# Graph attention and mixture-of-experts on eight cores: the order of the first loads, the place of the own-row transposes, and a late wait on the mask

## The chip, the cores and the metric

The kernel runs on the 8 cores of one Trainium2 chip. Every core runs the same program on its own rows; no core waits for another. A run's time is the device time of the slowest core, in microseconds (us). The engines of a core have an instruction queue each and work through it in order: TensorE (PE, matmuls and transposes into PSUM; PEld is its weight load), VectorE (DVE), ScalarE (ACT), GpSimd (POOL), and SyncE (SP), which here only issues the loads and stores. They wait for one another by semaphores.

## What is computed

`x` is 8 batches of 1024 nodes with 128 features, `adj` an 8 x 1024 x 1024 integer adjacency. One graph-attention layer on the layer-normed `x` is added to `x`, then a mixture of eight small expert networks on the layer-normed result is added to that:

```python
h = jnp.einsum('bnd,od->bno', x, W)
e = (h @ a_left)[:, :, None] + (h @ a_right)[:, None, :]
e = jnp.where(e > 0, e, 0.2 * e)
e = jnp.where(adj_matrix == 0, -1e9, e)
alpha = jax.nn.softmax(e, axis=-1)
gnn = jnp.einsum('bij,bjd->bid', alpha, h)
...
x = x + gnn(_layernorm(x), adj, W, a)
x = x + ffn(_layernorm(x), Wr, br, W1, ..., bo)
```

Each core owns 128 of the 1024 nodes (rows of the attention matrix) in all 8 batches, but needs all 1024 nodes of every batch as columns.

## The kernel before

**The attention part** goes through eight stages, one for each batch b. For a batch a core needs `x_t` (all 1024 nodes, 512 KB) and `adj_t` (its 128 adjacency rows, 512 KB). The steps, by engine:

- DVE: `batch_stats` (L569) and `batch_variance` (L576, `n_var`); POOL raises it to the power -1/2 (`rstd`, L350, `n_rstd`). DVE forms the column terms: `node_sums` (L581, dot products of node tiles with `wr_b`, in short "dots"; tiles that DVE leaves out are multiplied by POOL in `weighted`, L341, and summed by DVE in `node_sums_rest`, L596) and then `node_scores` (L621, `r_kept`). The row term is `own_sum` (L581 on `xw_one`; from batch 3 on it comes from own-row products of TensorE) and `own_score` (L613, `l_col`). POOL's `scaled` (L357, `xs`) makes the normed nodes that are later summed up. `weighted` waits for the load of its batch.
- ACT: `non_edges` (L428) turns `adj_t` into `mask`.
- PE: `row_scores` (L830 to L844) transposes the broadcast `r_kept` into PSUM (8 instructions, L840) and adds the mask (2 instructions, L843).
- ACT: `rising` (L437, `slope_part`); DVE: `scores` (L629) and `negate_max` (L634); ACT: `exponentials` (L446, `probs`).
- PE: `transpose_probs` (L857); ACT: `copy_pT` (L421, `probsT`); PE: `attend` (L868); ACT: `copy_attT` (L421, `attT`); PE: `project` (L878); DVE: `residual` (L646), statistics of the result (L650, L654, L658).

The loop index is s. In loop step s, PE does `row_scores(s+1)`, `project(s-1)`, `transpose_probs(s)`, `attend(s)`, and ACT does `exponentials(s)`, `copy_attT(s-1)`, `rising(s+1)`, `copy_pT(s)`, `non_edges(s+2)`. So every engine works on several batches at once, in an order written out by hand. DVE's order in a step s is `scores(s)`, `negate_max(s)`, `own_score(s+1)`, `node_scores(s+1)`, the statistics and the first dots of batch s+2, `residual(s-1)`, one more dot of batch s+2, the statistics of the residual. POOL goes `rstd(b)`, `scaled(b-1)`, `weighted(b+1)`.

**The own rows** (`own`, the core's 128 nodes of all batches, 512 KB) are loaded once. PE transposes five of them (L1001) into banks 6 and 7, ACT copies them to `ownT` (L500, L501), and PE multiplies them in loop step 1 (`own_rows`). The same banks then take `second_scales` (L973: eight transposes that spread a scale vector; it waits for `ownT_ready`), which ACT copies in `copy_s2` (L488, `s_b`). `residual(0)` needs `own` too.

**The loads** all stand in SP's queue. The first 11 of them (up to `w_raw`) wait for nothing; later ones wait for a free slot. `small` holds W, the attention vectors and all small parameters; DVE's first work is the mean of W, and `wr_b`, which the dots need, is made from it. `x0` is loaded in two halves.

**After the attention** PE is the bound: the expert layers run back to back to the end.

Of the kernel before, what the change touches and what calls it, by code (L numbers as in the profile page):

```python
# [8 lines left out]
P = 128  # L9
# [25 lines left out]
L_DVE = 3  # L35


def gat_moe(nc, x_pairs, x_own, adj, smalls, weights, out):
# [3 lines left out]
    B, _, TP, D, _ = x_pairs.shape  # L42
# [10 lines left out]
    with ctx:  # L53
# [228 lines left out]
        @block.sync  # L282
        def _(sp):
            def load_x(b):

                if b >= X_SLOTS:
                    sp.wait_ge(r_raw_ready, b - X_SLOTS + 1)
                    sp.wait_ge(xs_ready, b - X_SLOTS + 1)
                sp.dma_start(x_t[:, b % X_SLOTS], x_pairs[b].rearrange("p t d e -> p (t d e)")).then_inc(x_loaded[b % X_SLOTS], 16)

            def load_adj(b):

                if b >= ADJ_SLOTS:
                    sp.wait_ge(mask_ready, b - ADJ_SLOTS + 1)
                sp.dma_start(adj_t[:, b % ADJ_SLOTS], adj[b]).then_inc(adj_loaded[b % ADJ_SLOTS], 16)

            sp.dma_start(small[:], smalls).then_inc(small_loaded, 16)

            for i, part in enumerate((x_first_loaded, x_loaded[0])):
                pairs = slice(i * TP // 2, (i + 1) * TP // 2)  # L300
                sp.dma_start(x_t[:, 0].rearrange("p (t n) -> p t n", t=TP)[:, pairs],
                             x_pairs[0, :, pairs].rearrange("p t d e -> p t (d e)")).then_inc(part, 16)
            load_adj(0)
            load_x(1)
            load_adj(1)
            sp.dma_start(own[:], x_own).then_inc(own_loaded, 16)
            load_x(2)
            load_adj(2)
            load_x(3)
            sp.dma_start(w_raw[:].rearrange("p w n -> p (w n)"), weights.rearrange("p w e n -> p (w e n)")).then_inc(w_loaded, 16)  # L310
            load_adj(3)
            for b in range(4, B):
                load_x(b)
                load_adj(b)
            sp.wait_ge(y_ready, 1)
            sp.dma_start(out.rearrange("d b f -> d (b f)")[:, half(0)], y_out[:, half(0)]).then_inc(stored, 16)
            for i in range(2):
                sp.wait_ge(y_ready, i + 2)
                sp.dma_start(out.rearrange("d b f -> d (b f)")[:, half(1)][:, quarter(i)], y_out[:, half(1)][:, quarter(i)]).then_inc(stored, 16)
            sp.wait_ge(stored, 48)  # L320
# [98 lines left out]
        def _(act):  # L419
# [75 lines left out]
            non_edges(0)  # L495
            rising(0)
            non_edges(1)

            act.wait_ge(ownT_psum, 1)
            copy(ownT[:, 0:4].rearrange("p b n -> p (b n)"), bank[:, 6])  # L500
            copy(ownT[:, 4:B - L_DVE].rearrange("p b n -> p (b n)"), bank[:, 7, 0:(B - L_DVE - 4) * P]).then_inc(ownT_ready, 1)  # L501
            for s in range(B):
                exponentials(s)
                if s >= 1:
                    copy_attT(s - 1)
                if s + 1 < B:
                    rising(s + 1)
                else:

                    act.wait_ge(bn_step, 8)  # L510
                    relu1(0)
                copy_pT(s, 0)
                copy_pT(s, 1)
                if s == 0:
                    copy_s2(0)
                    copy_s2(1)
                if s + 2 < B:
                    non_edges(s + 2)
                if s in (3, 5):
                    normalise((s - 3) // 2)  # L520
                if s in (4, 6):
                    tokens_hi((s - 4) // 2)
# [36 lines left out]
        def _(dve):  # L559
# [184 lines left out]
            node_scores(0)  # L744
            dve.wait_ge(Wc_ready, 1)
            own_sum(0)
            batch_stats(1)
            own_score(0)
            node_sums(1, range(1))
            batch_variance(1)  # L750
            node_sums(1, range(1, DVE_TILES[1]))
# [75 lines left out]
        def _(pe):  # L827
            mm = nc.tensor.matmul

            def row_scores(b):  # L830

                pe.wait_ge(r_ready, b + 1)
                pe.wait_ge(mask_ready, b + 1)
                if b == 0:
                    pe.wait_ge(neg_ident_ready, 1)

                if b >= 1:
                    pe.wait_ge(score_ready, b)
                for t in range(T):
                    mm(rb[:, t * P:(t + 1) * P], r_kept[:, b % 2, t:t + 1].to_broadcast([P, P]), ident[:], start=(t % 4 == 0),  # L840
                       stop=False, is_transpose=True)
                for h in range(2):
                    last = mm(bank[:, h], neg_ident[:], mask[:, b % 2, half(h)], start=False, stop=True)  # L843
                last.then_inc(rb_psum, 1)  # L844
# [111 lines left out]
            def last_layers3():  # L956
# [6 lines left out]
                for i in range(2):  # L963
                    pe.wait_ge(gate_part, i + 1)
                    mm(last_y_ps[i], w_raw[:, 2, (E - 1) * P:E * P], a2_g[:, LAST % G_SLOTS, quarter(i)], start=False,
                       stop=True).then_inc(y_part, 1)

            def second_scales():

                pe.wait_ge(s2_ready, 1)  # L970
# [24 lines left out]
            keep_warm(6)  # L995

            row_scores(0)

            pe.wait_ge(own_loaded, 16)
            for i in range(B - L_DVE):  # L1000
                last = nc.tensor.transpose(bank[:, 6 + i // 4, (i % 4) * P:(i % 4 + 1) * P], own[:, L_DVE + i], ident[:])  # L1001
            last.then_inc(ownT_psum, 1)
            keep_warm(7)
            for s in range(B):
                if s + 1 < B:
# [7 lines left out]
                    tokens((s - 4) // 2)  # L1013
                transpose_probs(s)
                if s == 0:
                    second_scales()
                if s == 1:
                    own_rows()
# [82 lines left out]
```

## Time and profile before

| | us |
|---|---|
| time before, median of 3 runs | 113.42 (112.48 to 114.2) |
| time of the profiled execution | 112.3 |
| its span on the slowest core (core 6) | 110.3 |
| spans of the eight cores | 106.8 to 110.3 |
| busy on core 6: PE, DVE, ACT, POOL | 93.8, 72.6, 60.9, 49.9 |

The span goes from the first to the last instruction of a core; what lies around it in the profiled execution is 2.0 us. All times below are from the start of the span. In a row of the timeline the first number is the start, the second the duration, then engine, line, operation, tiles (out <- in) and shape, and in brackets, where the engine was idle before, how long and who ended it. A duration that is longer than that of the same instruction elsewhere is time in which the instruction was held up after it had started.

### The profile page before, as it was taken

Reading aid. Unit: us, or ns where it says so; the run is one execution under the profiler, and the core shown is the slowest. Engines: PE = TensorE matmul, PEld = TensorE weight load, DVE = VectorE, ACT = ScalarE, POOL = GpSimd, SP = SyncE. Lnnn points to the kernel's source line nnn. Section 1 sums busy time; section 2 is a strip of 40 time slices with the busy share of each in tenths; the row PEclk is TensorE's granted clock in tenths of the full one; section 3 lists DMA queues with packets and bytes.
Section 4 is the critical chain, followed back from the end, with each engine's and each line's share of the span. In section 5 each row is a group of like instructions: output and inputs, shape, how many; then the busy total and the mean of one; then the engine's idle time right before and its main releaser. Section 6 shows DMA issues by size and latency. Waiting matters only on the chain.

```text
span 110.3 us, 1705 instructions; the slowest of 8 cores (106.8 to 110.3 us)
## 1 busy us (share of the span) xinstructions
PE 93.8 (85%) x520; PEld 70.9 (64%) x524; DVE 72.6 (66%) x251; ACT 60.9 (55%) x101; POOL 49.9 (45%) x51
## 2 busy tenths in 40 slices
PE   4992881989987579859798999999999999999990
PEld 4891571879886368747688987677555454655470
DVE  0294989998999999899999640441645312243371
ACT  4114181998948589948984695789820232322200
POOL 3747457598939689997979830200000000000000
DMA  3899999999893540000000000000000000001002
GB/s 75 184 227 339 316 351 339 303 330 293 315 260 144 199 181 9 3 0 0 3 0 6 0 0 0 0 0 0 0 0 0 6 0 0 0 19 76 0 0 95
DMA packets 3320, 11.23 MB, mean 102 GB/s; under 512 B 368, under 2 KB 752, under 8 KB 3184
## 3 DMA queue, kind: packets, MB, share of 16 engines
q1 hardware_dynamic: 3312, 11.13, 31.8%
q8 instruction: 4, 0.07, 0.2%
q14 instruction: 4, 0.03, 0.1%
HBM read 10.61 MB, written 0.52 MB: 101 GB/s over the span
## 4 chain that ended last, share of the span: by engine, by line
PE 59%; DVE 20%; issue 13%; DMA 4%; ACT 2%; SPq 0%; DVEq 0%; ACTq 0%
PE bank L940 12%; PE bank L945 11%; PE bank L868 7%; PE bank L840 7%; DVE score L629 4%; DMA x_t<-x_pairs 4%; DVE n_stats L569 4%; PE bank L924 4%; DVE y_out L581 4%; PE bank L926 3%; PE bank L925 3%; PE bank L843 2%; PE bank L857 2%; PE bank L984 2%; DVE r_raw L596 1%
## 5 line engine op out<-in xcount | busy, mean ns | idle before, releaser
L477 ACT ACTIVATE a<-bank,bn_t,bn_s 128x512 f32<-128x512 f32 x16 | 12.4, 778 | 17.8 <-PE bank L926 17.8
L868 PE MATMUL bank<-probsT,xs 128*128 128x128 f32 x128 | 16.1, 279 | 2.9 <-ACT probsT L421 2.9
L350 POOL TENSOR_TENSOR n_rstd<-n_var,minus_half 128x8 f32<-128x8 f32 x8 | 13.1, 1638 | 10.2 <-DVE n_var L576 10.2
L868 PEld LDWEIGHTS bank<-probsT,xs 128*128 128x128 f32 x128 | 15.0, 192 | 4.2 <-issue 4.1
L840 PE MATMUL bank<-ident,r_kept 128*128 128x128 f32 x64 | 9.5, 297 | 8.0 <-DVE r_kept L621 6.1
L699 DVE SCALAR_TENSOR_TENSOR a_g<-bank,neg_t,route_b 128x512 f32<-128x512 f32 x9 | 6.8, 751 | 13.7 <-PE bank L940 10.9
L940 PE MATMUL bank<-a,w_raw 128*128 128x512 f32 x30 | 15.4, 595 | 0.0
L357 POOL TENSOR_TENSOR xs<-x_t,n_rstd 128x1024 f32<-128x1024 f32 x8 | 15.3, 1913 | 0.0
L840 PEld LDWEIGHTS bank<-ident,r_kept 128*128 128x128 f32 x64 | 7.5, 147 | 9.6 <-DVE r_kept L621 7.3
L945 PE MATMUL bank<-a_g,w_raw 128*128 128x512 f32 x28 | 13.6, 592 | 0.0
L446 ACT ACTIVATE probs<-score,neg_max 128x1024 f32<-128x1024 f32 x8 | 9.2, 1151 | 7.9 <-DVE neg_max L634 7.9
L569 DVE BATCH_NORM_STATS2 n_stats<-x_t 128x6 f32<-128x256 f32 x32 | 11.2, 410 | 2.7 <-DMA x_t<-x_pairs 2.7
L437 ACT ACTIVATE slope_part<-bank,l_col 128x1024 f32<-128x1024 f32 x8 | 8.9, 1116 | 6.6 <-PE bank L843 6.5
L428 ACT ACTIVATE mask<-adj_t,big 128x1024 bf16<-128x1024 int32 x8 | 9.3, 1157 | 3.0 <-DMA adj_t<-adj 3.0
L924 PE MATMUL bank<-xT_hi,w_hi 128*128 128x512 f32 x16 | 10.5, 657 | 0.0
L629 DVE CUSTOM_DVE_ANT_0 score<-bank,slope_part 128x1024 f32<-128x1024 f32 x8 | 9.7, 1209 | 0.5 <-ACT slope_part L437 0.5
L581 DVE CUSTOM_DVE_ANT_0 y_out<-x_t,wr_b 128x128 f32<-128x128 f32 x40 | 10.0, 284 | 0.0
L421 ACT ACTIVATE probsT<-bank 128x512 f32<-128x512 f32 x16 | 8.6, 594 | 0.0
L848 PE MATMUL bank<-ident 128*128 128x128 f32 x36 | 7.1, 373 | 1.6 <-POOL ident L329 1.6
L857 PE MATMUL bank<-ident,probs 128*128 128x128 f32 x64 | 8.3, 273 | 0.0
L341 POOL TENSOR_TENSOR xw<-x_t,wr_b 128x512 f32<-128x512 f32 x6 | 7.8, 1298 | 1.2 <-DMA x_t<-x_pairs 1.2
L940 PEld LDWEIGHTS bank<-a,w_raw 128*128 128x128 f32 x30 | 5.4, 190 | 4.5 <-issue 3.3
(124 smaller groups left out, 161.7 us busy)
## 6 DMA issues: line engine op xcount, KB each, us to landing
adj_t<-adj SPq DMA_DIRECT2D x8, 512.0 KB, 8.2
x_t<-x_pairs SPq DMA_DIRECT2D x7, 512.0 KB, 8.2
w_raw<-weights SPq DMA_DIRECT2D x1, 1536.0 KB, 17.0
x_t<-x_pairs SPq DMA_DIRECT2D x2, 256.0 KB, 4.4
own<-x_own SPq DMA_DIRECT2D x1, 512.0 KB, 10.7
out_T<-y_out SPq DMA_DIRECT2D x1, 256.0 KB, 2.0
out_T<-y_out SPq DMA_DIRECT2D x2, 128.0 KB, 1.9
small<-smalls SPq DMA_DIRECT2D x1, 117.0 KB, 2.6
```

The costliest lines, as they stand in the source:

```text
L350: tt(n_rstd[:, b % 3], n_var[:, b % 2], minus_half[:, 0:T], ALU.pow).then_inc(n_rstd_ready, 1)
L357: tt(xs[:, b % XS_SLOTS].rearrange("p (t e) d -> p t e d", e=2), pair_view(x_t[:, b % X_SLOTS]), n_rstd[:, b % 3].rearrange("p (t e) -> p ...
L477: nc.scalar.activation(a1[:, k % A1_SLOTS], bank[:, k % 2], ACT.Relu, bias=bn_t[:, e:e + 1], scale=bn_s[:, e:e + 1]).then_inc(a1_ready, 1)
L569: last = v.bn_stats(n_stats[:, b % 2, t], x_t[:, b % X_SLOTS, t * 2 * D:(t + 1) * 2 * D])
L581: return v.tensor_tensor_reduce(products, pair_view(x_t[:, b % X_SLOTS])[:, t // 2, t % 2], weights, 1.0, 0.0, ALU.mult, ALU.add, out)
L629: v.tensor_tensor_reduce(score[:, b % 2], rb, slope_part[:, b % 2], 1.0, -3e38, ALU.add, ALU.max, row_max[:, b % 2:b % 2 + 1]).then_inc(sc ...
L840: mm(rb[:, t * P:(t + 1) * P], r_kept[:, b % 2, t:t + 1].to_broadcast([P, P]), ident[:], start=(t % 4 == 0), stop=False, is_transpose=True)
L857: last = nc.tensor.transpose(bank[:, 2 + h, t * P:(t + 1) * P], probs[:, b % 2, q * P:(q + 1) * P], ident[:])
L868: last = mm(attT_ps, xs[:, b % XS_SLOTS, t], probsT[:, b % 2, t * P:(t + 1) * P], start=(t == 0), stop=(t == T - 1))
L924: mm(bank[:, k % 2], w1_hi[:, cols], xT_hi[:, half(h)], start=True, stop=False)
L940: mm(bank[:, 2 + k % 2], w_raw[:, 1, e * P:(e + 1) * P], a1[:, k % A1_SLOTS], start=True, stop=True).then_inc(z2_ready, 1)
L945: mm(bank[:, 6 + h], w_raw[:, 2, e * P:(e + 1) * P], a2_g[:, k % G_SLOTS], start=False, stop=(k in (E - 1, LAST - 2))).then_inc(y_psum, 1)
```

## The change

The diff does five things. SP issues the first half of `x0`, then `small`, then the second half of `x0`, then x1, adj0, adj1, x2, own, where it issued small, x0 (both halves), adj0, x1, adj1, own, x2; all loads behind these keep their places. PE transposes the own rows (now the function `transpose_own`) in loop step 0 behind `transpose_probs(0)` and right before `second_scales`, no longer before the loop. ACT copies `ownT` in loop step 0 behind `copy_pT(0, 1)` and before `copy_s2`, no longer before the loop. DVE does `own_score(0)` before `batch_stats(1)`, not behind it. And `row_scores` waits for the mask (and for `neg_ident`) between its transposes and its mask matmuls, no longer ahead of the transposes.

```diff
-            sp.dma_start(small[:], smalls).then_inc(small_loaded, 16)
-
             for i, part in enumerate((x_first_loaded, x_loaded[0])):
...
+                if i == 0:
+                    sp.dma_start(small[:], smalls).then_inc(small_loaded, 16)
+            load_x(1)
             load_adj(0)
-            load_x(1)
             load_adj(1)
+            load_x(2)
             sp.dma_start(own[:], x_own).then_inc(own_loaded, 16)
-            load_x(2)
             load_adj(2)
             load_x(3)
...
             non_edges(1)
-
-            act.wait_ge(ownT_psum, 1)
-            copy(ownT[:, 0:4].rearrange("p b n -> p (b n)"), bank[:, 6])
-            copy(ownT[:, 4:B - L_DVE].rearrange("p b n -> p (b n)"), bank[:, 7, 0:(B - L_DVE - 4) * P]).then_inc(ownT_ready, 1)
             for s in range(B):
...
                 copy_pT(s, 1)
                 if s == 0:
+                    act.wait_ge(ownT_psum, 1)
+                    copy(ownT[:, 0:4].rearrange("p b n -> p (b n)"), bank[:, 6])
+                    copy(ownT[:, 4:B - L_DVE].rearrange("p b n -> p (b n)"), bank[:, 7, 0:(B - L_DVE - 4) * P]).then_inc(ownT_ready, 1)
                     copy_s2(0)
...
             own_sum(0)
+            own_score(0)
             batch_stats(1)
-            own_score(0)
...
                 pe.wait_ge(r_ready, b + 1)
-                pe.wait_ge(mask_ready, b + 1)
-                if b == 0:
-                    pe.wait_ge(neg_ident_ready, 1)
...
+                if b == 0:
+                    pe.wait_ge(neg_ident_ready, 1)
+                pe.wait_ge(mask_ready, b + 1)
                 for h in range(2):
                     last = mm(bank[:, h], neg_ident[:], mask[:, b % 2, half(h)], start=False, stop=True)
...
+            def transpose_own():
+
+                pe.wait_ge(own_loaded, 16)
+                for i in range(B - L_DVE):
+                    last = nc.tensor.transpose(bank[:, 6 + i // 4, (i % 4) * P:(i % 4 + 1) * P], own[:, L_DVE + i], ident[:])
+                last.then_inc(ownT_psum, 1)
...
                 transpose_probs(s)
                 if s == 0:
+                    transpose_own()
                     second_scales()
```

(The five transposes that `transpose_own` holds are taken out ahead of `keep_warm(7)`, L999 to L1002.)

SP's queue at the start of the program, one piece of the difference (`-` before, `+` after; `x_t` of 128x512 are the two halves of x0, the `x_t` of 128x1024 are x1 and x2 in this order, `adj_t` adj0 and adj1):

```order
-L297 DMA small<-smalls 128x234
-L301 DMA x_t<-x_pairs 128x512 x2
-L295 DMA adj_t<-adj 128x1024
+L299 DMA x_t<-x_pairs 128x512
+L302 DMA small<-smalls 128x234
+L299 DMA x_t<-x_pairs 128x512
 L289 DMA x_t<-x_pairs 128x1024
-L295 DMA adj_t<-adj 128x1024
-L306 DMA own<-x_own 128x1024
+L295 DMA adj_t<-adj 128x1024 x2
 L289 DMA x_t<-x_pairs 128x1024
+L307 DMA own<-x_own 128x1024
```

`small` moved behind the first half of x0, adj0 behind x1, and own behind x2; x1 and x2 each stand one load of 512 KB earlier.

ACT's queue around loop step 0, one piece of the difference (`a` is the buffer that holds `ownT`, `s_b` the scales of `copy_s2`, `slope_part` is `rising`, `probs` is `exponentials`):

```order
 L428 ACTIVATE mask<-adj_t,big 128x1024
-L421 ACTIVATE a<-bank 128x512
-L421 ACTIVATE a<-bank 128x128
 L446 ACTIVATE probs,row_sum<-score,neg_max 128x1024
 L437 ACTIVATE slope_part<-bank,l_col 128x1024
 L421 ACTIVATE probsT<-bank 128x512 x2
+L421 ACTIVATE a<-bank 128x512
+L421 ACTIVATE a<-bank 128x128
 L421 ACTIVATE s_b<-bank 128x512 x2
 L428 ACTIVATE mask<-adj_t,big 128x1024
```

The two copies moved from ahead of `exponentials(0)` to behind `copy_pT(0, 1)`; behind them stand `copy_s2`, `non_edges(2)` and then `exponentials(1)`.

PE's queue from the first scores to `second_scales`, with the semaphores that it waits for, before:

```order
L840 MATMUL bank<-ident,r_kept 128x128 [waits neg_ident_ready,mask_ready,r_ready]
L840 MATMUL bank<-ident,r_kept 128x128 x7
L843 MATMUL bank<-mask,neg_ident 128x512 x2
L1001 MATMUL bank<-ident,own 128x128 [waits own_loaded]
L1001 MATMUL bank<-ident,own 128x128 x4
L848 MATMUL bank<-ident 128x128 x7
```

and after (line numbers are those of the changed file, L836 and L842 are `row_scores`, L847 `keep_warm`, L856 `transpose_probs`, L971 `transpose_own`, L979 `second_scales`):

```order
L836 MATMUL bank<-ident,r_kept 128x128 [waits r_ready]
L836 MATMUL bank<-ident,r_kept 128x128 x7
L842 MATMUL bank<-mask,neg_ident 128x512 [waits mask_ready,neg_ident_ready]
L842 MATMUL bank<-mask,neg_ident 128x512
L847 MATMUL bank<-ident 128x128 x7
...
L856 MATMUL bank<-ident,probs 128x128 [waits p_ready]
L856 MATMUL bank<-ident,probs 128x128 x7
L971 MATMUL bank<-ident,own 128x128 [waits own_loaded]
L971 MATMUL bank<-ident,own 128x128 x4
L979 MATMUL bank<-ident,bn_s 128x128 [waits ownT_ready,s2_ready]
```

The own-row transposes moved one loop step down, next to the instruction that waits for ACT's copy of their result; the wait for the mask moved behind the eight transposes of `r_kept`.

## Rows read from the trace of the kernel before

**Rows 1.** The head of the profile page, all cores.
```profile
span 110.3 us, 1705 instructions; the slowest of 8 cores (106.8 to 110.3 us)
```

**Rows 2.** Timeline of core 6, 0 to 22 us: who was released by which load.
```profile
3.35 0.29 DVE L733 BATCH_NORM_STATS2 W_stats<-small 128x6 f32<-128x128 f32 x1 [3.35 <-DMA small<-smalls]
5.47 1.44 DVE L569 BATCH_NORM_STATS2 n_stats<-x_t 128x6 f32<-128x256 f32 x4 [1.28 <-DMA x_t<-x_pairs]
9.36 1.15 ACT L428 ACTIVATE mask<-adj_t,big 128x1024 bf16<-128x1024 int32 x1 [3.04 <-DMA adj_t<-adj]
10.79 1.41 DVE L569 BATCH_NORM_STATS2 n_stats<-x_t 128x6 f32<-128x256 f32 x4 [1.47 <-DMA x_t<-x_pairs]
14.21 0.77 PE L1001 MATMUL bank<-ident,own 128*128 128x128 f32 x5 [0.81 <-DMA own<-x_own]
15.45 1.30 POOL L341 TENSOR_TENSOR xw<-x_t,wr_b 128x512 f32<-128x512 f32 x1 [1.19 <-DMA x_t<-x_pairs]
```

**Rows 3.** The same timeline: DVE, POOL and ACT around x2's arrival.
```profile
12.11 0.14 DVE L613 TENSOR_TENSOR l_col<-l_raw,n_rstd 128x1 f32<-128x1 f32 x1
16.71 1.94 POOL L357 TENSOR_TENSOR xs<-x_t,n_rstd 128x1024 f32<-128x1024 f32 x1
16.94 1.73 DVE L613 TENSOR_TENSOR l_col<-l_raw,n_rstd 128x1 f32<-128x1 f32 x1
18.59 0.15 DVE L621 SCALAR_TENSOR_TENSOR r_kept<-r_raw,n_rstd 128x8 f32<-128x8 f32 x1
18.84 1.15 ACT L446 ACTIVATE probs<-score,neg_max 128x1024 f32<-128x1024 f32 x1 [2.59 <-DVE neg_max L634]
```

**Rows 4.** Timeline of core 6, 15 to 27 us: work behind which own rows now go.
```profile
15.50 0.76 ACT L421 ACTIVATE a<-bank 128x512 f32<-128x512 f32 x2
21.07 1.04 PE L973 MATMUL bank<-ident,bn_s 128*128 128x128 f32 x8
...
22.32 1.10 ACT L421 ACTIVATE s_b<-bank 128x512 f32<-128x512 f32 x2
26.41 0.35 DVE L646 SCALAR_TENSOR_TENSOR x<-bank,row_rcp,own 128x128 f32<-128x128 f32 x1 [0.28 <-issue]
```

**Rows 5.** Timeline of core 6, 26 to 36 us: DVE and POOL in the third stage.
```profile
26.67 0.28 DVE L581 CUSTOM_DVE_ANT_0 y_out<-x_t,wr_b 128x128 f32<-128x128 f32 x1
27.36 1.91 POOL L357 TENSOR_TENSOR xs<-x_t,n_rstd 128x1024 f32<-128x1024 f32 x1
27.76 1.19 DVE L629 CUSTOM_DVE_ANT_0 score<-bank,slope_part 128x1024 f32<-128x1024 f32 x1
29.23 1.29 POOL L341 TENSOR_TENSOR xw<-x_t,wr_b 128x512 f32<-128x512 f32 x1
29.25 1.29 DVE L613 TENSOR_TENSOR l_col<-l_raw,n_rstd 128x1 f32<-128x1 f32 x1
30.46 0.15 DVE L621 SCALAR_TENSOR_TENSOR r_kept<-r_raw,n_rstd 128x8 f32<-128x8 f32 x1
35.74 1.21 DVE L629 CUSTOM_DVE_ANT_0 score<-bank,slope_part 128x1024 f32<-128x1024 f32 x1
```

**Rows 6.** Timeline of core 0, 12 to 19 us: POOL and DVE.
```profile
12.98 1.64 POOL L350 TENSOR_TENSOR n_rstd<-n_var,minus_half 128x8 f32<-128x8 f32 x1 [0.64 <-DVE n_var L576]
18.45 0.70 DVE L581 CUSTOM_DVE_ANT_0 y_out<-x_t,wr_b 128x128 f32<-128x128 f32 x1
```

**Rows 7.** Timelines of core 3 and of core 4: POOL's release by x2.
```profile
17.21 1.29 POOL L341 TENSOR_TENSOR xw<-x_t,wr_b 128x512 f32<-128x512 f32 x1 [3.66 <-DMA x_t<-x_pairs]
14.76 1.30 POOL L341 TENSOR_TENSOR xw<-x_t,wr_b 128x512 f32<-128x512 f32 x1 [0.76 <-DMA x_t<-x_pairs]
```

**Rows 8.** Timeline of core 6, PE: eight transposes of r_kept in two stages.
```profile
10.61 1.94 PE L840 MATMUL bank<-ident,r_kept 128*128 128x128 f32 x8 [1.94 <-issue]
18.80 1.09 PE L840 MATMUL bank<-ident,r_kept 128*128 128x128 f32 x8 [2.26 <-DVE r_kept L621]
```

**Rows 9.** Stretches of core 3: busy time (count) by engine, PEclk, DMA share, GB/s.
```profile
14.00:16.00 2.00, 2.00 (x12) 2.00 (x11) 1.00 (x7) 1.21 (x4) 0.00 (x0) 0.50 0.85 268
```

More of the change, by code:

```diff
@@ L997, in _ @@
             row_scores(0)
[L999 to L1002, printed above, removed]
             keep_warm(7)
```

## The prediction

> **What bounds the kernel now.** I read the head of the page first: the slowest core spans 110.3 us, the fastest 106.8 [rows 1], and the program is the same on all. The chain that ended last says the rest: from the expert layers on it is TensorE back to back, so that part is of fixed length; before it, the chain runs mostly through VectorE, with pieces in which VectorE waits. A change in the first 20 us therefore counts for as much as it moves the stages behind it. On core 6 the `scores` of the fourth batch start at 35.74 [rows 5], and what follows has the same length on all cores, to about 0.2 us; I follow the change up to `r_kept` of batch 3, at 30.46 [rows 5], and carry the shift to the end.
>
> Next I read the timeline of core 6 for who waits for a load. Loads arrive in the order of issue: `small` 3.35, first half of x0 5.47, adj0 9.36, x1 10.79, own 14.21, x2 15.45 [rows 2]. Of these x2 counts most. POOL's `weighted(2)` starts the moment x2 is there, `scaled(0)` follows at 16.71 and runs 1.94. DVE's `own_score(1)` (`l_col`), 0.14 long when POOL is still at 12.11, starts at 16.94 and takes 1.73: it ends when `scaled(0)` ends. Behind it stand `r_kept(1)` at 18.59 and, through `negate_max`, `exponentials(0)` at 18.84, for which ACT had idled 2.59 [rows 3]. So x2's arrival W sets the first stages: `exponentials(0)` starts at W + 3.39.
>
> The hold-up is a rule of the chip that the rows show: a DVE instruction with two operands in SBUF stands still while POOL works on SBUF tensors. Core 0 shows it for a dot: 0.70 there [rows 6], 0.28 without POOL beside it [rows 5]. The Trainium skill, SBUF — State Buffer, section "Who interferes with whom", states it: a DVE instruction with two SBUF inputs and a GpSimd instruction that reads SBUF exclude each other, whoever comes second is blocked until the other has ended. By that rule the trace agrees (1.73 for 0.14, and 0.70 for 0.28). Its consequence here is worked out below from the rows alone, and speaks against the change.
>
> **The change part by part, on core 6.**
>
> *x2 before own.* Both are 512 KB, so x2 should land where own did, 14.21 for 15.45 [rows 2]: **-1.24** at `exponentials(0)`, `r_kept(1)` and the second scores. That holds if POOL is free by 14.21; its `rstd(1)` follows x1, which moves from 10.79 to about adj0's 9.36. It holds also if DVE is held by `scaled(0)` again: the first scores would have to end before x2 arrives for DVE to slip through, and nothing moves them that far (next item). Bounds: 0 (bandwidth, not order, sets x2) and -1.24; I take -1.24, since arrivals follow the order of issue.
>
> *x1 before adj0, mask awaited late, `own_score(0)` early.* adj0 lands at x1's 10.79, its mask takes 1.15 [rows 2] and is done at 11.94. PE's eight transposes, which began at 10.61 and took 1.94 [rows 8], now run while the mask is made, so the mask matmuls start at about 11.95, and before at 12.55 (10.61 + 1.94). The first scores come about 0.5 earlier. Worth nothing: they are followed by the wait for POOL, which x2 sets. If that cover were gone it would be worth 0.5; if adj0 came 2 us later still, it would begin to cost.
>
> *Small behind the first half of x0.* Its arrival moves from 3.35 to between 3.35 and 5.47 [rows 2]. DVE must centre W (three short instructions of 0.3 each, an estimate from the 0.29 of the first [rows 2]) before the statistics of x0, which start at 5.47. So nothing is lost up to 4.6, and 0.9 at worst. On core 6 that hides under x2. On core 0 it does not (below). I take **+0.3** of 0 to 0.9.
>
> *Own rows in loop step 0.* PE's five transposes take 0.77 [rows 2] and lie under ACT's `copy_pT`. ACT's two copies take 0.76; they ran at 15.50, when ACT had nothing to do [rows 4]. Now they stand between `copy_pT(0, 1)` and `copy_s2`, and `second_scales` on PE, which ran at 21.07 beside `copy_pT`, cannot begin until they are done. `copy_s2` needs its first half (half of 1.04, 0.52 [rows 4]) and two hand-overs between engines (0.15 each, an estimate; `r_kept(1)` ends at 18.74 [rows 3] and PE starts at 18.80 [rows 8]). So `copy_s2`, started at 22.32 with no gap before it, is late by 0.76 + 0.52 + 0.3 = **1.6**; bounds 0.76 (PE's part hidden) and 2.1 (all of it waited for). Queued behind it on ACT: `non_edges(2)`, `exponentials(1)`, `copy_attT(0)`; for the last waits `project(0)`, for that `residual(0)`, which came at 26.41 after only 0.28 of idle time [rows 4]. ACT had no slack, so `residual(0)` is 1.6 late.
>
> *What DVE meets there.* In the shifted time scale (-1.24) POOL's `scaled(2)` runs from 26.12 to 28.03 and `weighted(4)` from 27.99 to 29.28 (27.36 + 1.91 and 29.23 + 1.29 [rows 5]). They depend on work ahead of `residual(0)` and are not late. `residual(0)` now starts at 26.41 - 1.24 + 1.6 = 26.77, the dot behind it at about 27.0, inside `scaled(2)`. Before, it started at 26.67, 0.7 ahead of `scaled(2)` [rows 5]. It is held until 28.03 and ends at about 28.2; in the shifted scale it would have ended at 25.64. So the third scores are late by **2.55** instead of 1.6. Without the rule they would be 1.6 late.
>
> *What it gives back.* `own_score(3)` waited 1.29 at 29.25, for `weighted(4)` [rows 5]. Now it comes at 28.01 + 2.55 = 30.56, when `weighted(4)` is long over, and takes 0.14 to 0.16: **-1.13**.
>
> Sum at `r_kept(3)` of core 6: -1.24 + 2.55 - 1.13 = **+0.2**. With the dot not held up: -0.8. What follows repeats as before, 0.2 later.
>
> *Which core is slowest.* On core 0 POOL's `rstd(1)` ends only at 12.98 + 1.64 = 14.62 [rows 6], so W is 14.62 there and not x2's arrival: 0.4 later than on core 6. Since all cores now meet the same hold-ups, the one with the latest W is the slowest: +0.2 + 0.4, and 0.3 for `small`: 110.3 + 0.9 = 111.2 span, 113.2 with the 2.0 around it (112.3 - 110.3). The median shown, 113.42, is 1.1 above the profiled execution. In it x2 came between 14.76 and 17.21 [rows 7] on the cores, and a late x2 is what would make another execution slower. The change puts x2 earlier, in a place that is closer packed. I let 0.4 of the 1.1 stand: **113.6**.
>
> **The rivals.**
>
> *Faster: DVE slips past POOL.* If the first scores, `own_sum(1)` and `own_score(1)` end before `weighted(2)` starts, DVE loses at most its 1.3 and not the 1.94 of `scaled(0)` as well: some 1.5 to 1.9 more gain, and with -1.24 and the second hold-up unchanged 111 to 112; with the dot slipping through too, 110.5. For it: x1 comes 1.4 earlier. Against it: the mask is not ready before 11.94, `rising` and the scores take 1.1 and 1.2 behind it, so they end near 15, and x2 would have to come later than that. It decides at W above 15.2.
>
> *Slower: PE's clock.* `row_scores(1)` took 1.09 on core 6 and `row_scores(0)` 1.94 [rows 8]; the second is the 1.2 GHz level, the first 2.4. On core 3 the granted clock was 0.50 in the whole stretch 14 to 16 [rows 9], after a gap without matmuls. Before, the own-row transposes at 14.21 and the warm-up matmuls behind them shortened PE's gap ahead of `r_kept(1)`; now the warm-up ends near 14.6 and the gap lasts until 17.4. If the clock falls, the transposes of `r_kept(1)` cost 0.85 more, those of `probs(0)` and `second_scales` as much again each, the own rows 0.5: 3 us, of which 1.0 is the dot's wait anyway: +1.5 to +2, 115 to 115.7. The Trainium skill, TensorE: Matmul & The Clock Gate, section "HAM oscillation — how this bites in real kernels", tells of this: a PE that idles falls back to the low level, and the next burst starts slow.
>
> *Slower: x2 does not move.* If its arrival is set by bandwidth and its neighbours, the 1.24 is not gained and the insertion still costs: 113.6 + 1.24, 114.9, and 115.5 with `small` at its worst.
>
> **How the numbers follow.** The forecast case, 112.3 to 114.9 with 113.6 as its middle: 0.60. DVE slips past POOL (110.5 to 112.3): 0.13, half of it over 2% faster. PE's clock (114.6 to 116.5): 0.18, over half of it over 2% slower. x2 does not move (114.5 to 116): 0.09, a third of it over 2% slower. 2%, about what a measurement of this kernel can tell from no change, is 2.3 us: under 111.15 is faster, over 115.7 slower. That gives 0.06 faster, 0.14 slower, 0.80 within. The range 112.0 to 115.7 leaves out about 0.1 below and 0.1 above.
>
> **What would show it.** In the profile after: POOL's `weighted(2)` waits for x2 at 13.4 to 14.6 on all cores, own lands last of the early loads. `l_col(1)` is long (over 1.3) on nearly every core. Between ACT's two copies of `ownT` and `copy_s2` there is a gap of about 0.8, and `residual(0)` waits for `project`, about 1.6. The dot behind it is long (over 1). `l_col(3)` is short. The spans of the cores lie closer together. Wrong would be: a short `l_col(1)` on the slowest core (the first rival), granted clock 0.50 between 17 and 22 on it (the second), x2 at 15 or later (the third), or `small` later than 5.5.

## The result, and the profile after

The changed kernel took **114.56 us**, the median of 11 runs (113.58 to 115.01); the kernel before, on the same chip, 112.58 (112.46 to 114.2). The ratio is **1.0133** [1.0099, 1.0167]: 1.3% slower, 1.5 us. The ratios here and below compare only executions outside the chip's second, slower state, with 95% intervals in brackets, so this one is not the quotient of the two medians (1.018), and executions of 127.51 us (experiment 2) and 325.17 us (experiment 5) are not in theirs. The 113.42 shown ahead of the prediction was high for the kernel before by 0.8.

The head and the clock line of the page after (40 slices of 2.8 us), core 6:

```profile
span 112.3 us, 1705 instructions; the slowest of 8 cores (107.0 to 112.3 us)
PEclk9999998599999999999999999999999999999999
```

The slowest core is core 6 again and its span is 2.0 longer [rows 1]. Its TensorE was granted the low level in slices 7 and 8 (the digits 8 and 5): 0.50 from about 19 to 22 us. Spans and clocks of all cores of this execution:

```profile
core 0: 110.5 us, clock 1.000
core 1: 110.2 us, clock 1.000
core 2: 110.9 us, clock 0.985
core 3: 109.7 us, clock 0.984
core 4: 110.8 us, clock 0.985
core 5: 109.8 us, clock 1.000
core 6: 112.3 us, clock 0.985
core 7: 107.0 us, clock 1.000
```

Seven cores lie within 2.6 us of one another. The eighth, core 7, is 2.7 below the next: there DVE slipped past POOL. Without it the cores lie closer together than before (106.8 to 110.3, [rows 1]), at a higher level; over all eight the spread grew from 3.5 to 5.3.

**The loads**, timeline of core 6 of the changed kernel, 0 to 16 us (start, duration, engine, line, operation, tiles and shape; idle time before and who ended it). It answers to [rows 2, 3]:

```profile
5.11 0.29 DVE L732 BATCH_NORM_STATS2 W_stats<-small 128x6 f32<-128x128 f32 x1 [5.11 <-DMA small<-smalls]
11.34 1.15 ACT L428 ACTIVATE mask<-adj_t,big 128x1024 bf16<-128x1024 int32 x1 [3.26 <-DMA adj_t<-adj]
14.41 1.23 DVE L628 CUSTOM_DVE_ANT_0 score<-bank,slope_part 128x1024 f32<-128x1024 f32 x1 [1.44 <-ACT slope_part L437]
14.81 1.29 POOL L341 TENSOR_TENSOR xw<-x_t,wr_b 128x512 f32<-128x512 f32 x1 [1.63 <-DMA x_t<-x_pairs]
15.56 0.70 DVE L580 CUSTOM_DVE_ANT_0 xw_one<-x_t,Wc_views 128x128 f32<-128x128 f32 x1
16.06 1.95 POOL L357 TENSOR_TENSOR xs<-x_t,n_rstd 128x1024 f32<-128x1024 f32 x1
16.30 1.73 DVE L612 TENSOR_TENSOR l_col<-l_raw,n_rstd 128x1 f32<-128x1 f32 x1
17.95 0.15 DVE L620 SCALAR_TENSOR_TENSOR r_kept<-r_raw,n_rstd 128x8 f32<-128x8 f32 x1
18.20 1.15 ACT L446 ACTIVATE probs<-score,neg_max 128x1024 f32<-128x1024 f32 x1 [2.79 <-DVE neg_max L633]
```

x2 lands at 14.81 and no longer at 15.45. `own_score(1)` (`l_col`) is 1.73 long again and ends with `scaled(0)` (`xs`), so `r_kept(1)` and `exponentials(0)` (`probs`) move by exactly the same 0.64.

**The own rows in loop step 0**, timeline of core 6, PE and ACT; it answers to [rows 4, 8]:

```profile
18.16 1.25 PE L836 MATMUL bank<-ident,r_kept 128*128 128x128 f32 x8 [3.38 <-DVE r_kept L620]
20.05 1.92 PE L856 MATMUL bank<-ident,probs 128*128 128x128 f32 x8
21.76 1.00 PE L971 MATMUL bank<-ident,own 128*128 128x128 f32 x5
23.71 1.06 PE L979 MATMUL bank<-ident,bn_s 128*128 128x128 f32 x8 [0.95 <-ACT a L421]
...
22.80 0.77 ACT L421 ACTIVATE a<-bank 128x512 f32<-128x512 f32 x2 [0.20 <-PE bank L971]
24.37 1.08 ACT L421 ACTIVATE s_b<-bank 128x512 f32<-128x512 f32 x2 [0.80 <-PE bank L979]
```

The same rows of core 0, whose clock stayed at 1.000:

```profile
17.22 1.09 PE L836 MATMUL bank<-ident,r_kept 128*128 128x128 f32 x8 [3.10 <-DVE r_kept L620]
18.58 1.07 PE L856 MATMUL bank<-ident,probs 128*128 128x128 f32 x8
19.49 0.71 PE L971 MATMUL bank<-ident,own 128*128 128x128 f32 x5
...
17.27 1.15 ACT L446 ACTIVATE probs<-score,neg_max 128x1024 f32<-128x1024 f32 x1 [2.51 <-DVE neg_max L633]
22.33 1.09 ACT L421 ACTIVATE s_b<-bank 128x512 f32<-128x512 f32 x2 [0.80 <-PE bank L979]
```

From `exponentials(0)` to `copy_s2` (`s_b`) core 6 took 3.48 before (22.32 - 18.84, [rows 3, 4]). Now core 0 takes 5.06 and core 6 6.17. The first difference, 1.58, is the insertion itself, with the 0.80 in which ACT waits for `second_scales`. The other 1.11 stands where core 6's TensorE is slower: `transpose_probs(0)` 1.92 for 1.07, own rows 1.00 for 0.71, 0.16 at `r_kept(1)`, 1.30 together, most of which ACT waits for. That the slow transposes are what costs the 1.11 is tested in experiment 3.

**What DVE meets**, core 6, DVE and POOL in the third stage; it answers to [rows 5]:

```profile
26.72 1.90 POOL L357 TENSOR_TENSOR xs<-x_t,n_rstd 128x1024 f32<-128x1024 f32 x1
28.44 0.35 DVE L645 SCALAR_TENSOR_TENSOR x<-bank,row_rcp,own 128x128 f32<-128x128 f32 x1 [2.97 <-issue]
28.57 1.30 POOL L341 TENSOR_TENSOR xw<-x_t,wr_b 128x512 f32<-128x512 f32 x1
28.71 1.31 DVE L580 CUSTOM_DVE_ANT_0 y_out<-x_t,wr_b 128x128 f32<-128x128 f32 x1
32.32 0.16 DVE L612 TENSOR_TENSOR l_col<-l_raw,n_rstd 128x1 f32<-128x1 f32 x1
32.43 0.17 DVE L620 SCALAR_TENSOR_TENSOR r_kept<-r_raw,n_rstd 128x8 f32<-128x8 f32 x1
37.72 1.21 DVE L628 CUSTOM_DVE_ANT_0 score<-bank,slope_part 128x1024 f32<-128x1024 f32 x1
```

The account on core 6, against [rows 3 to 5]: -0.64 up to `exponentials(0)`; +2.67 from there to `residual(0)` (26.41 to 28.44 is +2.03); +1.04 at the dot behind it; -1.13 at `own_score(3)`, short now. `r_kept(3)` is 1.97 late. From the fourth scores to the end of the span it is 74.6 in both (110.3 - 35.74 and 112.3 - 37.72), so the 2.0 arrives unchanged.

### The profile page after: what moved, and what is told of

It reads as the page before. It is cut to its first block, busy times and chain, and to the rows that moved or that the text cites. A ratio compares the mean times of both kernels' runs of the same rounds, so it can differ in the third digit from the quotient of the medians.

```text
span 112.3 us, 1705 instructions; the slowest of 8 cores (107.0 to 112.3 us)
## 1 busy us (share of the span) xinstructions
PE 94.5 (84%) x520; PEld 72.2 (64%) x524; DVE 71.8 (64%) x251; ACT 61.2 (55%) x101; POOL 49.9 (44%) x51
## 4 chain that ended last, share of the span: by engine, by line
PE 55%; DVE 16%; issue 13%; DMA 8%; ACT 4%; SPq 1%; DVEq 0%; ACTq 0%
PE bank L939 12%; PE bank L944 11%; DMA adj_t<-adj 8%; PE bank L867 5%; DVE score L628 4%; PE bank L836 4%; PE bank L923 4%; PE bank L925 3%; PE bank L924 3%; DVE y_out L580 3%; DVE n_stats L568 2%; PE bank L856 2%; PE bank L842 2%; PE bank L990 1%; DVE r_raw L595 1%
## 5 line engine op out<-in xcount | busy, mean ns | idle before, releaser
L836 PE MATMUL bank<-ident,r_kept 128*128 128x128 f32 x64 | 9.6, 299 | 6.7 <-DVE r_kept L620 6.7
L836 PEld LDWEIGHTS bank<-ident,r_kept 128*128 128x128 f32 x64 | 7.7, 148 | 7.9 <-DVE r_kept L620 7.8
L580 DVE CUSTOM_DVE_ANT_0 y_out<-x_t,wr_b 128x128 f32<-128x128 f32 x40 | 11.0, 311 | 0.0
L856 PE MATMUL bank<-ident,probs 128*128 128x128 f32 x64 | 9.2, 291 | 0.0
L847 PE MATMUL bank<-ident 128*128 128x128 f32 x36 | 7.1, 372 | 1.6 <-POOL ident L329 1.6
L856 PEld LDWEIGHTS bank<-ident,probs 128*128 128x128 f32 x64 | 8.1, 152 | 0.5 <-ACT probs L446 0.3
```

Source lines behind the costliest of these rows:

```text
L580: return v.tensor_tensor_reduce(products, pair_view(x_t[:, b % X_SLOTS])[:, t // 2, t % 2], weights, 1.0, 0.0, ALU.mult, ALU.add, out)
L856: last = nc.tensor.transpose(bank[:, 2 + h, t * P:(t + 1) * P], probs[:, b % 2, q * P:(q + 1) * P], ident[:])
```

## The experiments

All ratios are to the kernel before, timed on the same chip in the same session; its medians were 112.4, 112.7 and 112.6 in the three sessions.

**1. Own rows back ahead of the loop, new load order kept.**

```diff
             non_edges(1)
+            act.wait_ge(ownT_psum, 1)
+            copy(ownT[:, 0:4]...)
+            copy(ownT[:, 4:B - L_DVE]...).then_inc(ownT_ready, 1)
             for s in range(B):
...
             keep_warm(7)
+            transpose_own()
```

(and both taken out of loop step 0)

> The changed kernel with the own-row transposes back ahead of the loop (behind the warm-up matmuls) and ACT's two copies ahead of exponentials(0); loads in the changed order. Theory 1 (the own rows in loop step 0 are what costs: copies 0.77, second_scales 1.06 no longer beside copy_pT, then the dot held up): residual(0) comes 1.5 to 2.5 earlier relative to x2's arrival, r_kept(3) 1.5 earlier, and the time falls to 112.5 to 113.2, ratio to the kernel before 0.998 to 1.006. Theory 2 (the loads are what costs: small or adj0 too late): the time stays at 114 to 114.6, ratio 1.013. Theory 3 (TensorE's clock): own rows arrive at 15 to 17, so PE still idles before r_kept(1); little change, 113.8 to 114.5.

Measured: 112.32 us, ratio **0.9942** [0.9892, 0.9992]. This is a little below theory 1's range. The own-row transposes stand behind the warm-up matmuls here, and stood ahead of them in the kernel before. What is left of the change (the load order, the later wait on the mask, `own_score(0)` early) gains about 0.6%, with 0.1 to 1.1 inside the interval; the place of the own rows costs 1.9% and turns it into a loss.

**2. The own rows in loop step 0 alone, old load order**: experiment 1's edit the other way round, in the kernel before.

> The kernel before with only the own rows moved: PE's five transposes and ACT's two copies in loop step 0, loads in the old order. Theory 1: the insertion alone costs 1.4 to 2.0 at r_kept(3) on a core where DVE was held by POOL's scaled(0), up to 2.5 on the others, and nothing is gained on x2, so the time is 113.8 to 115, ratio 1.012 to 1.022, the same as the changed kernel or slower. Theory 2 (the loads cost): ratio 1.000 to 1.004.

Measured: 115.12 us, ratio **1.0227** [1.0151, 1.0303]. The insertion costs 2.3% here and 1.9% by experiment 1, which the intervals do not tell apart. The slowest core of the profiled execution, core 4, span 113.0; PE and ACT:

```profile
18.60 1.97 PE L839 MATMUL bank<-ident,r_kept 128*128 128x128 f32 x8 [3.17 <-DVE r_kept L620]
21.21 1.91 PE L856 MATMUL bank<-ident,probs 128*128 128x128 f32 x8
22.92 1.27 PE L971 MATMUL bank<-ident,own 128*128 128x128 f32 x5
25.80 1.09 ACT L421 ACTIVATE s_b<-bank 128x512 f32<-128x512 f32 x2 [0.80 <-PE bank L979]
```

All three bursts of TensorE run at the low level (granted 0.50 from 18 to 24). Whether the clock is the cause of time or only goes with it, the next run decides.

**3. TensorE's clock held.** The changed kernel with more warm-up matmuls behind `row_scores(0)`:

```diff
             row_scores(0)
-            keep_warm(7)
+            keep_warm(18)
```

> The changed kernel with keep_warm(18) for keep_warm(7) behind row_scores(0): TensorE's dummy matmuls, which ended at 14.8 on core 6 of the changed kernel (13.06 + 1.72), now go on for about 2.7 us more (22 records of 0.12), to about 17.5, 0.7 before r_kept(1) at 18.16. Theory 1 (the clock is part of the loss: the gap of 3.4 us before r_kept(1) lets it fall, and then the transposes of probs(0) take 1.92 for 1.07 and the own rows 1.00 for 0.71): all cores show r_kept(1) in 1.09, probs(0) in 1.07, own rows in 0.71 to 0.77; residual(0) on the slowest core comes about 1.2 us earlier; ratio to the kernel before 1.002 to 1.008. Theory 2 (the loss is ACT's inserted copies and the dot behind weighted(4); the clock only chooses which core is the slowest): at most 0.3 us, ratio 1.010 to 1.015. Theory 3 (the clock falls all the same, whatever runs before): the same long transposes on one or two cores and no change in the time.

Measured: 112.86 us, ratio **1.0032** [1.0, 1.0063], the first theory's range. PE on core 4, the slowest with core 5 (both 111.2):

```profile
13.62 4.18 PE L847 MATMUL bank<-ident 128*128 128x128 f32 x36
18.09 1.09 PE L836 MATMUL bank<-ident,r_kept 128*128 128x128 f32 x8 [0.28 <-DVE r_kept L620]
19.44 1.07 PE L856 MATMUL bank<-ident,probs 128*128 128x128 f32 x8
20.35 0.71 PE L971 MATMUL bank<-ident,own 128*128 128x128 f32 x5
```

In 11 runs of the changed kernel, 61 of the 88 spans had a mean clock under 0.99; they averaged 111.3 us, the other 27 109.7. In 12 runs of this one a single span of 96 had (0.985, 112.4 us), and all 96 averaged 110.2. `residual(0)` on core 4 came at 27.25, on core 6 of the changed kernel at 28.44. So the clock costs about 1.0% of the time of the changed kernel. The Trainium skill, TensorE: Matmul & The Clock Gate, section "HAM oscillation — how this bites in real kernels", has the same pattern for a matmul kernel that waits for loads: each burst behind a wait starts slow. The traces agree with it in part: with the wait filled, `transpose_probs(0)` takes 1.07 for 1.92; but on core 6 of the changed kernel the burst behind the wait began at the high level (granted 0.97 from 18 to 19) and fell to the low one only then.

**4. The clock held, and the own rows early**: experiment 1 with `keep_warm(11)`.

> The changed kernel with the own-row transposes and copies back ahead of the loop (0.9942 alone) and keep_warm(11) for keep_warm(7). With the changed kernel at 1.0133 and the one that only holds TensorE's clock at 1.0032, this run divides the price of the inserted own rows into its two parts. Theory 1 (two parts of about 1 per cent each: the clock, and ACT's and TensorE's place in loop step 0): with the clock held in both, moving the own rows early still gains 0.8 to 1.2 per cent on 1.0032, ratio 0.990 to 0.995, and cores whose own rows arrive before 15 show no low clock. Rival (it is all clock: with the clock held it does not matter where the own rows stand): 0.999 to 1.006.

Measured: 111.69 us, ratio **0.9917** [0.9878, 0.9957]. Against experiment 3, with the clock held in both, the place of the own rows costs 1.15%: what is left of the insertion when TensorE runs at full speed (in the rows of core 0, the 1.58 in ACT's queue; the dot behind `residual(0)` took 1.17 there). The rival is out. Against experiment 1, holding the clock gains 0.25% where the own rows stand early, which the intervals do not tell from nothing. So of the 1.9% about 1.15 is the place itself, and the rest goes with the clock, which seems dearer at the new place; the intervals are too wide to show that.

**5. Own before x2 again**, the rest as changed:

```diff
-            load_x(2)
             sp.dma_start(own[:], x_own).then_inc(own_loaded, 16)
+            load_x(2)
```

> The changed kernel with own loaded before x2 again, as before the change; all else as changed. Theory 1 (order of issue sets the arrival, and x2 sets the stage): weighted(2) begins 0.6 to 1.3 later, near 15.5 on core 6, and since the inserted own rows keep their cost the kernel is slower than the changed one by as much: ratio to the kernel before 1.017 to 1.025. Rival (bandwidth sets x2, or the own load's late place costs something itself): within 0.3 us of the changed kernel, ratio 1.010 to 1.016.

Measured: 115.49 us (median of six runs), ratio **1.0244** [1.0204, 1.0285]. The same edit was run once more for its profile:

> The changed kernel with own loaded before x2, a second time, for its profile (timed before: 1.0244). Theory 1 (order of issue sets the arrival): weighted(2) begins at 14.8 to 16 on all cores, 0.6 to 2 later than in the changed kernel (13.1 to 14.9), own arrives before it; on cores where x2 comes late enough DVE slips past POOL (l_col(1) 0.16 near 14.6), on the others r_kept(1) comes at 17.5 to 19, and with the inserted own rows the slowest core ends 1 to 1.5 later. Rival: weighted(2) begins as in the changed kernel and the loss lies elsewhere.

Measured: 115.4 us of two runs (1.0251 [1.0144, 1.0358]). POOL's `weighted(2)` starts at 14.82 to 16.93 on the eight cores, in the changed kernel at 13.06 to 14.90. The slowest core, core 2, span 114.1 (POOL, DVE, PE):

```profile
16.63 1.29 POOL L341 TENSOR_TENSOR xw<-x_t,wr_b 128x512 f32<-128x512 f32 x1 [3.32 <-DMA x_t<-x_pairs]
18.11 1.73 DVE L612 TENSOR_TENSOR l_col<-l_raw,n_rstd 128x1 f32<-128x1 f32 x1
19.97 1.97 PE L836 MATMUL bank<-ident,r_kept 128*128 128x128 f32 x8 [3.98 <-DVE r_kept L620]
```

Order of issue does set x2's arrival, and x2 before own is worth 1.1% in this kernel. Part of that may again be the clock: on this core TensorE stood idle for 3.98 ahead of `r_kept(1)`, and the eight transposes took 1.97 for 1.09. No run separates it.

**6. `small` first again**, the rest as changed:

```diff
+            sp.dma_start(small[:], smalls).then_inc(small_loaded, 16)
             for i, part in enumerate((x_first_loaded, x_loaded[0])):
...
-                if i == 0:
-                    sp.dma_start(small[:], smalls).then_inc(small_loaded, 16)
```

> The changed kernel with small issued first again, ahead of both halves of x0; all else as changed. Theory 1: small's lateness (5.1 for 3.35) hides under x2's arrival; the time stays within 0.4 of the changed kernel, ratio 1.010 to 1.016. Theory 2 (the late small costs): r_kept(0) and all behind it 0.4 to 0.9 earlier, 113.6 to 114.0, ratio 1.005 to 1.009.

Measured: 114.03 us, ratio **1.0143** [1.0089, 1.0196]: no difference from the changed kernel that can be seen. `small` lands at 2.90 to 3.49 here, in the changed kernel at 4.49 to 5.59; if that costs anything it is little, though 0.3 us would lie inside the interval.

**7. POOL's order: `scaled(0)` ahead of `weighted(2)`** in the changed kernel, so that `scaled(0)` does not queue behind x2:

```diff
-            weighted(2)
             scaled(0)
+            weighted(2)
```

> The changed kernel with one more swap on POOL: scaled(0) ahead of weighted(2), so that the 1.9 us of scaled(0) run while x2 is still on its way. Theory 1 (DVE's own_sum(1) and own_score(1) wait for POOL's SBUF work, not for x2 itself): POOL is through with both at about max(rstd(1) end + 1.9, x2) + 1.3, 16.2 to 16.5 for 17.0 to 18.0, so r_kept(1) comes 1.0 to 1.5 earlier, the time is 113.0 to 113.6, ratio 1.000 to 1.006. Theory 2 (DVE waits for x2 or for its own work): r_kept(1) and the time unchanged, ratio 1.013.

Measured: 113.16 us, ratio **1.0049** [1.0013, 1.0084], 0.8% below the changed kernel. DVE on core 3 (its `scaled(0)` ran from 13.34 to 15.24):

```profile
15.29 1.35 DVE L580 CUSTOM_DVE_ANT_0 xw_one<-x_t,Wc_views 128x128 f32<-128x128 f32 x1
16.76 0.17 DVE L620 SCALAR_TENSOR_TENSOR r_kept<-r_raw,n_rstd 128x8 f32<-128x8 f32 x1
```

DVE meets one POOL instruction here, where on core 6 of the changed kernel it met two. `r_kept(1)` starts at 16.1 to 17.0 on the eight cores, in the changed kernel at 14.6 to 18.0: the latest comes 1.0 earlier, while core 3 itself gains nothing (16.76 for 16.61).

**8. Experiments 1 and 7 together.**

> The changed kernel with the own-row transposes and copies back ahead of the loop and with scaled(0) ahead of weighted(2) on POOL. Alone, the first gave 0.9942 and the second (with the own rows in loop step 0) 1.0049 against 1.0133 of the changed kernel: 1.9 and 0.8 per cent. Theory 1 (they act at different places, ACT's queue in step 0 and DVE's hold-up before r_kept(1), and so add up): 0.984 to 0.989. Rival (the second only moves the hold-up: what DVE gains before r_kept(1) it meets again at the dots beside scaled(2) and weighted(4), and the own load, which arrives at 15 to 16, is then in the way of r_kept(1) on TensorE): 0.992 to 0.998, as with the first alone.

Measured: 111.58 us, ratio **0.991** [0.9868, 0.9953], between the two theories: they add up in part at most, and the intervals do not tell it from experiment 1 alone. `r_kept(1)` comes at 16.1 to 16.6 on seven cores, but further on DVE meets POOL again: on three of them `own_score(3)` or `r_kept(3)` is 1.28 to 1.30 long. The slowest core, core 4, was held by late loads: adj0 was there at 12.75 only, so that `r_kept(1)` came at 17.81, and own at 17.92; the copies of the own rows stand in ACT's queue ahead of `exponentials(0)`, which started at 19.38 (16.3 to 17.0 on the others).

**9. The same with `keep_warm(11)`.**

> The kernel of the run with own rows early and scaled(0) first, and keep_warm(11) for keep_warm(7): the warm-up then ends near 15, where the own rows arrive, and TensorE has hardly a gap before r_kept(1) at 16.1 to 17. With the own rows early and keep_warm(7), r_kept(1) took 1.84 to 1.86 and probs(0) 1.55 to 1.57 on cores 0 and 6. Theory 1 (the clock costs 0.8 + 0.5 on the path there): r_kept(1) in 1.09, probs(0) in 1.07, and the time 0.5 to 1.2 us below that of the kernel with keep_warm(7): ratio 0.976 to 0.985. Rival (what is gained there waits for weighted(3) or x3 anyway): within 0.3 us of it.

Measured: ratio **0.9896** [0.9835, 0.9957], from three of six runs (the median of all six is 112.53 us). The 0.5 to 1.2 us expected over experiment 8 can't be seen (0.1% apart, inside both intervals); there only 19 of 72 spans had a clock under 0.99.

**10. `scaled(0)` first in the kernel before**, with its own load order:

> The kernel before with scaled(0) ahead of weighted(2) on POOL, loads in the old order. Theory 1 (what r_kept(1) waits for is scaled(0) when it stands behind a weighted(2) that waits for x2; x2's arrival then no longer matters): scaled(0) runs at about 13 to 16, l_col(1) and r_kept(1) are free by 16, on the slowest cores 1 to 2.5 us earlier than 18.6; ratio 0.988 to 0.995, about as good as with the new load order and the same edit (0.991). Rival (on the cores where DVE slipped past POOL before, r_kept(1) at 14.8 to 15.9, scaled(0) now holds it up, and rstd(1) at 14.3 to 14.6 sets the rest): 0.996 to 1.004, and the load order is what made 0.991.

Measured: 112.09 us, ratio **0.9955** [0.9918, 0.9991], on the border of the two theories. It does not settle how much of the 0.991 belongs to the load order.

No version beat the kernel before by more than about 1%.

## Why the prediction was right or wrong

The time, 114.56, lies in the range (112.0 to 115.7) and the verdict "within 2%" was the likeliest. The forecast itself, 113.6, was 1.0 too low: it gave +0.9 to the span, and the span grew by 2.0. That it came so near was in part luck. On core 6 its steps gave +0.2 at `r_kept(3)`, where 1.97 was measured; the 0.7 that it then added for core 0 and for `small`, and the 0.4 for the base, had no counterpart. By its own steps:

- **x2 before own: right in direction, half the size.** Forecast -1.24 on core 6, measured -0.64. On all cores x2 came at 13.06 to 14.90 (13.4 to 14.6 expected). The step took own's old arrival for x2's new one; on the core that ends last it came 0.6 later than that. Behind x2 the chain on core 6 was as described: `l_col(1)` held by `scaled(0)`, `exponentials(0)` at W + 3.39 before and after.
- **"x2's arrival sets the first stages": true on two cores only.** In the kernel before, `own_score(1)` stood through `scaled(0)` on cores 4 and 6. On the other six it took 0.16 and began before POOL's `weighted(2)`; core 3, where x2 came last (17.21, [rows 7]), started `exponentials(0)` before x2 was there:

```profile
14.73 0.16 DVE L613 TENSOR_TENSOR l_col<-l_raw,n_rstd 128x1 f32<-128x1 f32 x1
15.58 1.15 ACT L446 ACTIVATE probs<-score,neg_max 128x1024 f32<-128x1024 f32 x1
```

  So a late x2 did not make a core slow. With x2 earlier, DVE stands through `scaled(0)` on six cores (0 to 4 and 6). `exponentials(0)` came 1.40 and 0.64 earlier on cores 4 and 6, but 1.3 to 2.2 later on cores 1, 2 and 3. The new order helps the cores that were held before and takes from the others; experiment 1, +0.6%, fits that.
- **x1 before adj0, mask awaited late, `own_score(0)` early: off the path**, as said. The first scores on core 6 started at 14.41 for 14.59, 0.2 earlier and not 0.5, since adj0 came at 11.34, 0.55 later than assumed. No run tried these edits alone.
- **`small`: 5.11 on core 6, 4.49 to 5.59 on all**, one of them just past the 5.5 named as wrong. Experiment 6 shows no price, but could not have seen 0.3.
- **Own rows in loop step 0, ACT: right, 1.6 forecast, 1.58 measured** on core 0; ACT's wait for `second_scales` was 0.80, as named.
- **The step that failed: "+1.6" as the whole delay of `residual(0)` on core 6.** It was 2.67. The missing 1.1 is TensorE at the low level, the sign by which the prediction would know its rival "PE's clock", given 0.18 and a price of 1.5 to 2 net, which was too high. The run with the clock held gives 1.0% of the time back, so this rival was no rival: it happened on top of the forecast. The reason named for it, that TensorE's own-row transposes had shortened the gap ahead of `r_kept(1)` (idle 2.26 in [rows 8], now 3.38), is not shown. With the own rows early (experiment 1) five of the eight cores were granted 0.50 at much the same place, between 17 and 21, four of them behind a last gap of only 0.75 to 1.35; PE on core 6 of that run:

```profile
16.63 1.86 PE L837 MATMUL bank<-ident,r_kept 128*128 128x128 f32 x8 [0.75 <-DVE r_kept L621]
```

  The kernel before loses the clock as well: 279 of its 496 spans in the three sessions had a mean clock under 0.99, with the own rows early 35 of 80, in the changed kernel 61 of 88. What the runs show is that the low level is dear at the new place (1.0%) and not seen at the old one (0.25%); why it falls on one core and not on another stays open, and no run held it in the kernel before.
- **`row_scores(0)`, 1.94, as the 1.2 GHz level [rows 8]: not in the profile.** It has a granted clock of 1.00 for core 6 from 10 to 12, before and after the change. Why those eight took 1.94 stays open.
- **The dot held up: right**, +1.04 for 0.95. On core 0 it was held by `scaled(2)`, as forecast; on core 6, which was later, by `weighted(4)` (28.71 to 30.02 in the rows above). The Trainium skill, SBUF — State Buffer, section "Who interferes with whom", has a DVE instruction with two SBUF inputs contend with a GpSimd instruction that reads SBUF. The traces agree for `scaled` and `weighted`; for `rstd` they do not (last section), and the measurement decides.
- **`own_score(3)` short: right**, -1.13 as forecast.
- **"Core 0 is the slowest, by `rstd(1)`, +0.4": wrong.** `rstd(1)` ended at 13.17 on core 0, before x2 came: x1, which it follows, had moved forward, as the prediction itself had said. The slowest core, 6, had the latest `r_kept(1)` (17.95) and lost the clock behind it. Cores 3 and 4 lost it too, but had `r_kept(1)` at 16.61 and 16.49; core 2 had it at 17.87, with the clock back by then.
- **The base.** The 0.4 added for the distance of 113.42 from the profiled execution had no counterpart: with more runs the median before was 112.58. And the part behind the fourth scores was 74.5 to 75.1 long on the eight cores before, a spread of 0.6 and not of 0.2; on core 6 it did not change.

The rival "DVE slips past POOL" happened in full on core 7 alone (`weighted(2)` at 14.88, `scores(0)` already at 13.05; span 107.0); on core 5 `own_score(1)` stood 1.12 through `weighted(2)` and then got ahead of `scaled(0)`. Two cores in eight cannot move a time that the slowest sets.

## What to carry to other kernels

A small piece of TensorE's work that is moved out of a wait has a price in two parts: the queue that it moves into (1.15% here), and what the clock costs at the new place (the rest of 1.9%, less firmly shown). The two are added, not weighed as alternatives. Where an engine has to stand idle ahead of such a place, a few dummy matmuls are the cheap half of the repair (1.0% here); with the own rows early they bought nothing that could be seen (experiments 4 and 9).

When a load is moved forward, take as its new arrival what all cores show, not the arrival of the load whose place it takes on one core; and judge by the slowest core, since gains on the others do not show. Ask also what the engine that the load releases will then meet: POOL, released earlier, got ahead of DVE on four more cores.

## What the runs showed of the hardware

The idle time ahead of a burst did not by itself decide the clock. With 3.10 us of it ahead of `r_kept(1)` core 0 of the changed kernel kept the high level; core 4, also with 3.10, lost it within these eight transposes:

```profile
16.72 1.66 PE L836 MATMUL bank<-ident,r_kept 128*128 128x128 f32 x8 [3.10 <-DVE r_kept L620]
```

Core 6 (3.38) lost it while the burst was under way, 1.25 for the eight transposes and then 1.92 for the next eight; core 3 (3.06) behind the eight, 1.09 and then 1.91. What sets the cores apart is not shown. With that gap filled, 95 of 96 spans had a mean clock of 0.99 or more.

A DVE instruction that waits beside POOL gets in between two POOL instructions that follow on each other. On core 6 (first rows of the loads, above) `xw_one` stood from 15.56 until `weighted(2)` was over at 16.10, then ran, though `scaled(0)` followed at once; only the next, `l_col`, stood through `scaled(0)`. On core 0, where the first scores ended a little after `scaled(0)` had begun, `xw_one` itself stood through it:

```profile
14.82 1.90 POOL L357 TENSOR_TENSOR xs<-x_t,n_rstd 128x1024 f32<-128x1024 f32 x1
14.90 1.97 DVE L580 CUSTOM_DVE_ANT_0 xw_one<-x_t,Wc_views 128x128 f32<-128x128 f32 x1
16.91 0.16 DVE L612 TENSOR_TENSOR l_col<-l_raw,n_rstd 128x1 f32<-128x1 f32 x1
```

Either way one `scaled(0)` is paid in full, in whichever instruction it falls; so "`l_col(1)` long on nearly every core", as the prediction had it, was seen on core 6 only (over 1.3), while on five cores (0 to 4) `xw_one` stood there, 1.18 to 1.97 long; cores 5 and 7 got past `scaled(0)`.

Not every POOL instruction holds DVE up. Beside `rstd(1)` on core 6 of the changed kernel (11.55 to 13.19) the dots, with two operands in SBUF, took 0.28 to 0.31, as without POOL; so "while POOL works on SBUF tensors", as the prediction put it, is too wide:

```profile
11.55 1.64 POOL L350 TENSOR_TENSOR n_rstd<-n_var,minus_half 128x8 f32<-128x8 f32 x1 [0.76 <-DVE n_var L575]
11.83 0.28 DVE L580 CUSTOM_DVE_ANT_0 y_out<-x_t,wr_b 128x128 f32<-128x128 f32 x1
```
